# One kernel, four small edits: diagonal products on TensorE for the last three pairs, freed banks, another output order, two front steps swapped

## The chip, the cores and the metric

The kernel runs on one core of one Trainium2 chip. A core has five engines that run their own instruction streams and meet at semaphores: TensorE (PE; its weight loads are listed apart as PEld), VectorE (DVE), ScalarE (ACT), GpSimd (POOL) and SyncE (SP), which only issues transfers here. The metric is the device time of one execution in microseconds. A profiled execution also has a span, from its first to its last instruction.

## The reference, cut to what matters

```python
# x (64, 64, 256) f32, cond_512 (64, 128), H = 64, D = 256, C = 128
dg = conditions @ down_gamma;  db = conditions @ down_beta
ug = conditions @ up_gamma;    ub = conditions @ up_beta
w_down = down_project[None] * dg[:, None, :] + db[:, None, :]
down = jnp.einsum('bsd,bdh->bsh', hidden_states, w_down)
act = relu(down)
w_up = up_project[None] * ug[:, None, :] + ub[:, None, :]
up = jnp.einsum('bsh,bhd->bsd', act, w_up)
return up + hidden_states          # and the caller adds x once more: x + (up + x)
```

The kernel never builds the per-row weights. For a row of x it computes `x @ down_project`, scales by dg, and adds `sum(x) * db`; after the relu it computes `act @ up_project`, multiplies by ug, adds `sum(act) * ub`, and adds 2x.

## The kernel before, in words

x is laid out as 128 partitions (64 batch rows times two halves of the sequence) by 32 tiles of 256 values. Two tiles make a pair; there are 16 pairs (0 to 15) in ten groups of sizes 1, 1, 2, 2, 2, 2, 2, 2, 1, 1. Everything is float32. Group g passes through these steps:

- `transpose_x` (L323, instruction at L333): TensorE transposes its tiles into the two `xT_ps` banks; it waits for the group's slice of x and for the copy of the group before.
- `move_xT` (L172, L177): ScalarE copies `xT_ps` to SBUF.
- `down` (L338, L350): products with `down_project` and with ones (the row sum) into bank `g % 2` of `down_ps`.
- `scale_down` (L236, L243) on VectorE multiplies by dg and db, `add_down` (L137, L142) on GpSimd adds the halves, `relu` (L181, L185) on ScalarE makes `act`.
- `up` (L355, L368): for each pair n, two products of 257 columns into half `n % 2` of `up_ps`. The 257th column is `sum(act)`.
- `multiply_ug` (L252, L257) on VectorE, in place in PSUM; `move_sum` (L188, L192) on ScalarE copies the sum out; `add_x` (L260, L263) on VectorE writes `2x + product` to `out_sb`; `scale_ub` (L194, L201) on ScalarE makes `ub * sum(act)` in two halves; `add_ub` (L145, L149) on GpSimd adds it. Pair 15 alone has its ub part added by VectorE (L267, L270).
- SyncE issues the transfer of a group to DRAM (L127) once `out_ready` says that GpSimd is done with it.

The order on each engine is written out by hand in the loops at the end of each engine's function; every engine runs strictly in that order. Because `up_ps` holds two pairs, the up product of pair n waits for `add_x` of pair n - 2 (`resid_ready`, L365). The six warm-up products at L301 only keep TensorE busy at the start.

## Time and profile before

| | |
|---|---|
| three timed runs | 49.66, 47.96, 49.62 us; median 49.62 |
| the profiled execution | 47.71 us, span 45.7 us |
| mean granted TensorE clock | 0.91 of 2.4 GHz |
| TensorE busy | 35.4 us (77%) |
| VectorE, ScalarE, GpSimd busy | 28.5, 27.5, 25.4 us |

The shares are means over the whole span. The first 9 us wait for inputs, the middle is one engine at its limit, and the last 8 us are a chain through several engines and the transfers, so the table says little until the stretches are read one by one. The span ends when the last output transfer has landed. In the lists below every line begins with a start time in microseconds from the span's beginning; an idle time in brackets is the engine's wait just before, with what ended it.

### The profile page before, as it was taken

The page shows a single profiled execution, that of the slowest core. Times are in us where ns is not written, and L with a number is a line of the kernel's source. Part 1 is how long each engine was busy: PE and PEld are TensorE (multiplying, and loading weights), DVE is VectorE, ACT ScalarE, POOL GpSimd, SP SyncE. Part 2 cuts the span into 40 slices and gives each one's busy share as a digit, 9 for nine tenths or more (in the row PEclk, how much of TensorE's full clock was granted, in tenths as well). Part 3 has the DMA queues.
Part 4 walks back from the last instruction along what each step waited for, and adds up shares of the span by engine and source line. Part 5 has one row for each costly group of instructions (what it writes and reads, how often), then busy time and mean ns, then how long its engine had stood idle before and what let it go on. Part 6 is the DMA issues. An engine that isn't in the chain of part 4 may idle for free.

```text
span 45.7 us, 1059 instructions
## 1 busy us (share of the span) xinstructions
PE 35.4 (77%) x375; PEld 25.5 (56%) x375; DVE 28.5 (62%) x50; ACT 27.5 (60%) x68; POOL 25.4 (56%) x31
## 2 busy tenths in 40 slices
PE   0999999569999999999999999999997239300000
PEld 0997896058865856766766766748875036000000
DVE  2002033420874757989989989999879993898000
ACT  0390503408089288489999999869959489380000
POOL 3200002100300980970998998998998999989100
PEclk9999999999999999999999999999999985555555
DMA  0397989999999935005000560550650640644891
GB/s 0 77 270 204 322 228 312 333 319 362 376 402 423 393 133 226 23 38 192 14 0 0 204 255 7 226 233 0 255 204 14 280 179 0 262 197 168 324 384 48
DMA packets 3973, 9.01 MB, mean 197 GB/s; under 512 B 960, under 2 KB 1408, under 8 KB 3968
## 3 DMA queue, kind: packets, MB, share of 16 engines
q1 hardware_dynamic: 3584, 8.75, 52.1%
q10 hardware_dynamic: 384, 0.20, 1.7%
q8 instruction: 3, 0.05, 0.4%
q14 instruction: 2, 0.02, 0.1%
HBM read 4.75 MB, written 4.19 MB: 196 GB/s over the span
## 4 chain that ended last, share of the span: by engine, by line
PE 44%; DMA 12%; DVE 10%; SPq 6%; issue 5%; ACT 5%; POOL 4%; POOLq 3%; ACTq 1%
PE down_ps L350 21%; PE up_ps L368 18%; DMA x_sb<-in_x 12%; DVE up_ps L257 6%; PE xT_ps L333 6%; ACT ub_part L201 3%; POOLq L37 3%; DVE out_sb L263 3%; POOL out_sb L149 3%; SPq L119 3%; SPq L113 2%; DVE scaled L243 2%; ACT act L185 2%; POOL down_sum L142 2%; SPq L116 1%
## 5 line engine op out<-in xcount | busy, mean ns | idle before, releaser
L149 POOL TENSOR_TENSOR out_sb<-out_sb,ub_part 128x512 f32<-128x512 f32 x15 | 19.1, 1273 | 6.3 <-ACT ub_part L201 6.1
L201 ACT ACTIVATE ub_part<-ugb,act_sum 128x256 f32<-128x256 f32 x30 | 12.9, 495 | 0.0
L177 ACT ACTIVATE xT<-xT_ps 128x1024 f32<-128x1024 f32 (+1 forms) x10 | 8.5, 854 | 5.4 <-PE xT_ps L333 5.4
L368 PE MATMUL up_ps<-up_sb,act 64*128 64x257 f32 x64 | 10.3, 438 | 1.9 <-DVE out_sb L263 1.8
L142 POOL TENSOR_TENSOR down_sum<-scaled 128x256 f32<-128x256 f32 (+1 forms) x10 | 6.2, 621 | 9.9 <-DVE scaled L243 9.9
L257 DVE TENSOR_TENSOR up_ps<-up_ps,ugb 128x512 f32<-128x512 f32 x16 | 10.6, 696 | 1.2 <-PE up_ps L368 1.1
L263 DVE SCALAR_TENSOR_TENSOR out_sb<-x_sb,up_ps 128x512 f32<-128x512 f32 x16 | 10.7, 681 | 1.0 <-ACT act_sum L192 0.9
L350 PE MATMUL down_ps<-xT,dp_sb 128*64 128x256 f32 (+1 forms) x80 | 9.5, 362 | 0.0
L243 DVE TENSOR_TENSOR scaled<-down_ps,coef 128x512 f32<-128x512 f32 (+1 forms) x10 | 5.8, 584 | 5.2 <-PE down_ps L350 4.9
L368 PEld LDWEIGHTS up_ps<-up_sb,act 64*128 64x128 f32 x64 | 5.8, 196 | 5.6 <-ACT act L185 4.9
L350 PE MATMUL down_ps<-xT,ones 128*64 128x256 f32 (+1 forms) x80 | 8.8, 341 | 0.0
L333 PEld LDWEIGHTS xT_ps<-ident,x_sb 64*128 64x128 f32 x128 | 5.6, 143 | 2.6 <-DMA x_sb<-in_x 1.8
L333 PE MATMUL xT_ps<-ident,x_sb 64*128 64x64 f32 x128 | 6.1, 229 | 0.9 <-DMA x_sb<-in_x 0.9
L350 PEld LDWEIGHTS down_ps<-xT,ones 128*64 128x64 f32 x80 | 5.6, 143 | 1.7
L350 PEld LDWEIGHTS down_ps<-xT,dp_sb 128*64 128x64 f32 x80 | 5.0, 144 | 1.6
L192 ACT ACTIVATE act_sum<-up_ps 128x2 f32<-128x2 f32 x16 | 2.7, 170 | 4.7 <-DVE up_ps L257 4.6
L185 ACT ACTIVATE act<-down_sum 128x256 f32<-128x256 f32 (+1 forms) x10 | 3.7, 373 | 1.4 <-POOL down_sum L142 1.0
L301 PE MATMUL down_ps<-warm_sb 128*128 128x128 f32 x12 | 2.9, 435 | 1.1 <-DVE warm_sb L225 1.1
L301 PEld LDWEIGHTS down_ps<-warm_sb 128*128 128x128 f32 x12 | 2.6, 330 | 1.1 <-DVE warm_sb L225 1.1
L168 ACT ACT_TABLE_LOAD x1 | 1.3, 1283 | 1.9 <-issue 1.9
L230 DVE COPY condT<-up_ps 128x128 f32<-128x128 f32 x1 | 0.3, 292 | 3.2 <-PE up_ps L306 3.2
L250 DVE COPY ugb<-up_ps 128x512 f32<-128x512 f32 x1 | 0.7, 691 | 1.0 <-PE up_ps L319 1.0
(18 smaller groups left out, 6.5 us busy)
## 6 DMA issues: line engine op xcount, KB each, us to landing
x_sb<-in_x SPq DMA_DIRECT2D x6, 512.0 KB, 8.1
out<-out_sb SPq DMA_DIRECT2D x6, 512.0 KB, 2.6
x_sb<-in_x SPq DMA_DIRECT2D x4, 256.0 KB, 7.4
out<-out_sb SPq DMA_DIRECT2D x4, 256.0 KB, 2.4
up_sb<-in_L_cond_up_project ACTq DMA_DIRECT2D x2, 64.0 KB, 3.7
up_cond<-in_L_cond_up_gamma SPq DMA_DIRECT2D x1, 128.0 KB, 3.6
up_cond<-in_L_cond_up_beta SPq DMA_DIRECT2D x1, 128.0 KB, 3.7
dp_sb<-in_L_cond_down_project SPq DMA_DIRECT2D x1, 64.0 KB, 3.0
```

Of the source, the lines that this page charges most:

```text
L142: nc.gpsimd.tensor_tensor(down_sum[:, g % 2, 0:cols], scaled[:, g % 2, 0:cols], scaled[:, g % 2, cols:2 * cols], ALU.add).then_inc(down_su ...
L149: nc.gpsimd.tensor_tensor(out_sb[:, tiles, :], out_sb[:, tiles, :], ub_part[:, n % 4], ALU.add).then_inc(out_ready, 1)
L177: nc.scalar.activation(xT[:, g % 2, 0:2 * cols].rearrange("d (m r p) -> d r m p", r=2, p=HALF), xT_ps[:, :, 0:cols].rearrange("d r (m p) - ...
L185: nc.scalar.activation(act[:, g % 2, 0:SIZES[g]].rearrange("h a p -> h (a p)"), down_sum[:, g % 2, 0:SIZES[g] * P], ACT.Relu).then_inc(act ...
L201: nc.scalar.activation(ub_part[:, n % 4, j, :], ugb[:, 1, :], ACT.Copy, scale=act_sum[:, n % 4, j:j + 1]).then_inc(ub_part_ready, 1)
L243: nc.vector.tensor_tensor(scaled[:, g % 2, 0:2 * cols].rearrange("h (k a p) -> h k a p", k=2, p=P), down_ps[:, g % 2, 0:2 * cols].rearrang ...
L257: nc.vector.tensor_tensor(block_ps, block_ps, ugb[:, 0, :].unsqueeze(1).to_broadcast([P, 2, D]), ALU.mult).then_inc(ug_part_ready, 1)
L263: nc.vector.scalar_tensor_tensor(out=out_sb[:, tiles, :], in0=x_sb[:, tiles, :], scalar=2.0, in1=up_ps[:, n % 2, :, 0:D], op0=ALU.mult, op ...
L301: mm(down_ps[:, 0, 0:P], warm_sb[:, :], warm_sb[:, :], start=True, stop=True)
L333: last = nc.tensor.transpose(xT_ps[:, r, at:at + HALF], x_sb[rows, 2 * FIRST[g] + i, c * P:(c + 1) * P], ident[rows, rows])
L350: last = mm(down_ps[j * H:(j + 1) * H, g % 2, k * pairs * P:(k + 1) * pairs * P], dp_sb[:, c, :] if k == 0 else ones[:, :], chunks[:, c, : ...
L368: last = mm(up_ps[:, n % 2, j, 0:D + 1], act[rows, g % 2, n - FIRST[g], :], up_sb[rows, :], start=True, stop=True)
```

## The change

For the last three pairs (13, 14, 15; `LATE = 3`) TensorE builds the rest of the result in a bank of its own: a product of the matrix `twice` (2 on the diagonal) with x, and on top of it, for each tile, a product of a diagonal matrix of `sum(act)` with the broadcast ub. ScalarE makes these diagonals (`make_diag`) in place of `scale_ub`; VectorE multiplies by ug into `out_sb` and then adds the bank (`add_rest`). Pair 12's up product goes to the `xT_ps` banks, which are free by then, and the halves of `up_ps` shift by one for the pairs behind it. SyncE sends pair 14 ahead of pairs 12 and 13, and ScalarE's queue sends pair 15. On TensorE, group 1's down product moves ahead of group 2's transposes, and group 1's up product ahead of group 2's down product. GpSimd takes both last down sums ahead of pair 10's addition.

```diff
 LAST = NP - 1
+LATE = 3
 WARM = 6
...
         ident = sbuf("ident", [P, P])
+        twice = sbuf("twice", [P, P])
+        sum_diag = sbuf("sum_diag", [P, LATE, 2, P])
         warm_sb = sbuf("warm_sb", [P, P])
...
         ug_part_ready = sem("ug_part_ready")
-        ub_added = sem("ub_added")
+        sum_diag_ready = sem("sum_diag_ready")
+        rest_ps_ready = sem("rest_ps_ready")
         resid_ready = sem("resid_ready")
         out_ready = sem("out_ready")
+        def up_banks(n):
+            if n == NP - 4:
+                return xT_ps[:, :, :]
+            if n == LAST:
+                return up_ps[:, 0]
+            return up_ps[:, (n if n < NP - 4 else n + 1) % 2]
+        def rest_bank(n):
+            if n == LAST:
+                return up_ps[:, 1, 0, :]
+            return down_ps[:, n - (NP - LATE), :]
...
-            for g in range(NG):
+            for g in range(NG - 3):
                 tiles = tiles_of(FIRST[g], SIZES[g])
-                if g < NG - 1:
-                    sp.wait_ge(out_ready, FIRST[g + 1])
-                else:
-                    sp.wait_ge(resid_ready, NP)
+                sp.wait_ge(out_ready, FIRST[g + 1])
                 sp.dma_start(out_rows[:, tiles, :], out_sb[:, tiles, :]).then_inc(out_done, 16)
+            tiles = tiles_of(LAST - 1, 1)
+            sp.wait_ge(resid_ready, NP - 1)
+            sp.dma_start(out_rows[:, tiles, :], out_sb[:, tiles, :]).then_inc(out_done, 16)
+            tiles = tiles_of(FIRST[NG - 3], SIZES[NG - 3])
+            sp.wait_ge(out_ready, NP - LATE)
+            sp.dma_start(out_rows[:, tiles, :], out_sb[:, tiles, :]).then_inc(out_done, 16)
             sp.wait_ge(out_done, 16 * NG)
...
                                     base=0, pattern=[[-1, P]], channel_multiplier=1).then_inc(ident_ready, 1)
+            nc.gpsimd.memset(twice[:, :], 0.0).then_inc(zeroed, 1)
+            pool.wait_ge(zeroed, 2)
+            nc.gpsimd.affine_select(out=twice[:, :], in_=twice[:, :], compare_op=ALU.not_equal, fill=2.0,
+                                    base=0, pattern=[[-1, P]], channel_multiplier=1).then_inc(twice_ready, 1)
...
             add_down(1)
-            for s in range(NG - 1):
+            for s in range(NG - 4):
                 add_ub(FIRST[s])
-                if s + 2 < NG - 1:
-                    add_down(s + 2)
-                if s == NG - 4:
-                    add_down(NG - 1)
+                add_down(s + 2)
                 for n in range(FIRST[s] + 1, FIRST[s + 1]):
                     add_ub(n)
+            add_down(NG - 2)
+            add_down(NG - 1)
+            for n in range(FIRST[NG - 4], NP - LATE):
+                add_ub(n)
...
                     act_e.wait_ge(ub_part_ready, 2 * (n - 3))
-                nc.scalar.activation(act_sum[:, n % 4, :], up_ps[:, n % 2, :, D], ACT.Copy).then_inc(act_sum_ready, 1)
+                nc.scalar.activation(act_sum[:, n % 4, :], up_banks(n)[:, :, D], ACT.Copy).then_inc(act_sum_ready, 1)
...
+            def make_diag(n):
+                act_e.wait_ge(act_sum_ready, n + 1)
+                for j in range(2):
+                    nc.scalar.activation(sum_diag[:, n - (NP - LATE), j, :], ident[:, :], ACT.Copy,
+                                         scale=act_sum[:, n % 4, j:j + 1]).then_inc(sum_diag_ready, 1)
             move_xT(0)
...
             move_xT(2)
-            for s in range(NG - 2):
+            for s in range(NG - 3):
                 move_sum(FIRST[s])
...
                 relu(s + 1)
-                if s == NG - 3:
-                    relu(NG - 1)
                 for n in range(FIRST[s], FIRST[s + 1]):
                     scale_ub(n)
+            relu(NG - 2)
+            relu(NG - 1)
+            move_sum(LAST - 3)
+            move_sum(LAST - 2)
+            make_diag(LAST - 2)
             move_sum(LAST - 1)
+            scale_ub(LAST - 3)
             move_sum(LAST)
-            scale_ub(LAST - 1)
+            make_diag(LAST - 1)
+            make_diag(LAST)
+            tiles = tiles_of(LAST, 1)
+            act_e.wait_ge(resid_ready, NP)
+            act_e.dma_start(out_rows[:, tiles, :], out_sb[:, tiles, :]).then_inc(out_done, 16)
...
                     dve.wait_ge(ugb_ready, 1)
-                block_ps = up_ps[:, n % 2, :, 0:D]
-                nc.vector.tensor_tensor(block_ps, block_ps, ugb[:, 0, :].unsqueeze(1).to_broadcast([P, 2, D]),
+                block_ps = up_banks(n)[:, :, 0:D]
+                product = block_ps if n < NP - LATE else out_sb[:, tiles_of(n, 1), :]
+                nc.vector.tensor_tensor(product, block_ps, ugb[:, 0, :].unsqueeze(1).to_broadcast([P, 2, D]),
                                         ALU.mult).then_inc(ug_part_ready, 1)
...
                 nc.vector.scalar_tensor_tensor(out=out_sb[:, tiles, :], in0=x_sb[:, tiles, :], scalar=2.0,
-                                               in1=up_ps[:, n % 2, :, 0:D],
+                                               in1=up_banks(n)[:, :, 0:D],
                                                op0=ALU.mult, op1=ALU.add).then_inc(resid_ready, 1)
-            def add_ub(n):
-                dve.wait_ge(act_sum_ready, n + 1)
-                for j in range(2):
-                    nc.vector.scalar_tensor_tensor(out=up_ps[:, n % 2, j, 0:D], in0=ugb[:, 1, :],
-                                                   scalar=act_sum[:, n % 4, j:j + 1], in1=up_ps[:, n % 2, j, 0:D],
-                                                   op0=ALU.mult, op1=ALU.add).then_inc(ub_added, 1)
-                dve.wait_ge(ub_added, 2)
+            def add_rest(n):
+                dve.wait_ge(ug_part_ready, n + 1)
+                dve.wait_ge(rest_ps_ready, n - (NP - LATE) + 1)
+                tiles = tiles_of(n, 1)
+                nc.vector.tensor_tensor(out_sb[:, tiles, :], rest_bank(n).rearrange("p (j d) -> p j d", j=2),
+                                        out_sb[:, tiles, :], ALU.add).then_inc(resid_ready, 1)
...
             scale_down(1)
-            for s in range(NG - 2):
+            for s in range(NG - 4):
                 pairs = range(FIRST[s], FIRST[s + 1])
...
                     multiply_ug(n)
-                if s == NG - 4:
-                    scale_down(NG - 2)
                 for n in pairs:
                     add_x(n)
-                if s < NG - 4:
-                    scale_down(s + 2)
-                if s == NG - 4:
-                    scale_down(NG - 1)
+                scale_down(s + 2)
+            multiply_ug(LAST - 5)
+            multiply_ug(LAST - 4)
+            scale_down(NG - 2)
+            add_x(LAST - 5)
+            scale_down(NG - 1)
+            add_x(LAST - 4)
+            multiply_ug(LAST - 3)
+            multiply_ug(LAST - 2)
             multiply_ug(LAST - 1)
+            add_x(LAST - 3)
             multiply_ug(LAST)
-            add_x(LAST - 1)
-            add_ub(LAST)
-            add_x(LAST)
+            for n in range(NP - LATE, NP):
+                add_rest(n)
...
                         pe.wait_ge(ugb_ready, 1)
-                    if n >= 2:
+                    if 2 <= n < NP - 4:
                         pe.wait_ge(resid_ready, n - 1)
+                    if n == NP - 4:
+                        pe.wait_ge(xT_ready, NG)
+                    if NP - 4 < n < LAST:
+                        pe.wait_ge(resid_ready, n - 2)
+                    if n == LAST:
+                        pe.wait_ge(ug_part_ready, LAST - 1)
+                        pe.wait_ge(act_sum_ready, LAST - 1)
                     for j in range(2):
                         rows = slice(j * H, (j + 1) * H)
-                        last = mm(up_ps[:, n % 2, j, 0:D + 1], act[rows, g % 2, n - FIRST[g], :], up_sb[rows, :],
+                        last = mm(up_banks(n)[:, j, 0:D + 1], act[rows, g % 2, n - FIRST[g], :], up_sb[rows, :],
                                   start=True, stop=True)
                     last.then_inc(up_ps_ready, 1)
+            def start_rest(n):
+                if n == NP - LATE:
+                    pe.wait_ge(twice_ready, 1)
+                if n < LAST:
+                    pe.wait_ge(scaled_ready, NG - LAST + n + 1)
+                else:
+                    pe.wait_ge(ug_part_ready, LAST)
+                    pe.wait_ge(act_sum_ready, LAST)
+                tiles = tiles_of(n, 1)
+                mm(rest_bank(n), twice[:, :], x_sb[:, tiles, :].rearrange("p j d -> p (j d)"), start=True, stop=False)
+            def end_rest(n):
+                at = n - (NP - LATE)
+                pe.wait_ge(sum_diag_ready, 2 * (at + 1))
+                for j in range(2):
+                    last = mm(rest_bank(n)[:, j * D:(j + 1) * D], sum_diag[:, at, j, :], ugb[:, 1, :],
+                              start=False, stop=j == 1)
+                last.then_inc(rest_ps_ready, 1)
...
             ugb_rows()
-            for s in range(NG):
-                if s + 2 < NG:
-                    transpose_x(s + 2)
-                if s + 1 < NG - 1:
-                    down(s + 1)
-                if s == NG - 3:
-                    down(NG - 1)
+            down(1)
+            transpose_x(2)
+            up(0)
+            transpose_x(3)
+            up(1)
+            down(2)
+            for s in range(2, NG - 3):
+                transpose_x(s + 2)
+                down(s + 1)
                 up(s)
+            transpose_x(NG - 1)
+            down(NG - 2)
+            down(NG - 1)
+            up(NG - 3)
+            start_rest(LAST - 2)
+            up(NG - 2)
+            start_rest(LAST - 1)
+            up(NG - 1)
+            end_rest(LAST - 2)
+            start_rest(LAST)
+            end_rest(LAST - 1)
+            end_rest(LAST)
```

On TensorE near the start, before (x16 is one group's transposes; `down_ps` rows are down products, `up_ps` rows up products of one pair):

```order
L319 MATMUL up_ps<-up_cond,condT 128x512
L333 MATMUL xT_ps<-ident,x_sb 128x64 x16
L350 MATMUL down_ps<-xT,dp_sb 64x128 x4
L350 MATMUL down_ps<-xT,ones 64x128 x4
L368 MATMUL up_ps<-up_sb,act 128x257 x2
L333 MATMUL xT_ps<-ident,x_sb 128x64 x16
L350 MATMUL down_ps<-xT,dp_sb 64x256 x4
L350 MATMUL down_ps<-xT,ones 64x256 x4
L368 MATMUL up_ps<-up_sb,act 128x257 x2
```

and now:

```order
L363 MATMUL up_ps<-up_cond,condT 128x512
L394 MATMUL down_ps<-xT,dp_sb 64x128 x4
L394 MATMUL down_ps<-xT,ones 64x128 x4
L377 MATMUL xT_ps<-ident,x_sb 128x64 x16
L419 MATMUL up_ps<-up_sb,act 128x257 x2
L377 MATMUL xT_ps<-ident,x_sb 128x64 x16
L419 MATMUL up_ps<-up_sb,act 128x257 x2
L394 MATMUL down_ps<-xT,dp_sb 64x256 x4
L394 MATMUL down_ps<-xT,ones 64x256 x4
```

Group 1's down products (64x128) stand ahead of group 2's transposes, and its up product stands two rows ahead of where it was, before group 2's down products (64x256).

On ScalarE at the same place, now; the L204 rows are the copies of `xT_ps`, L212 the relus, L219 the sums, L228 the ub parts:

```order
L204 ACTIVATE xT<-xT_ps 128x2x4x64 x2
L212 ACTIVATE act<-down_sum 128x128
L204 ACTIVATE xT<-xT_ps 128x2x8x64
L219 ACTIVATE act_sum<-up_ps 128x2
L204 ACTIVATE xT<-xT_ps 128x2x8x64
L212 ACTIVATE act<-down_sum 128x128
L228 ACTIVATE ub_part<-ugb,act_sum 128x256 x2
L219 ACTIVATE act_sum<-up_ps 128x2
L204 ACTIVATE xT<-xT_ps 128x2x8x64
L212 ACTIVATE act<-down_sum 128x256
```

Nothing moved here: the relu of group 1 (second L212 row) still stands behind the copy of group 3's transposes (the third L204 row).

On TensorE at the end, now, from the down products of group 9 (L432 is the product with `twice`, L438 the ones with the diagonals):

```order
L394 MATMUL down_ps<-xT,dp_sb 64x128 x4
L394 MATMUL down_ps<-xT,ones 64x128 x4
L419 MATMUL xT_ps<-up_sb,act 128x257 x2
L419 MATMUL up_ps<-up_sb,act 128x257 x2
L432 MATMUL down_ps<-x_sb,twice 128x512
L419 MATMUL up_ps<-up_sb,act 128x257 x2
L432 MATMUL down_ps<-x_sb,twice 128x512
L419 MATMUL up_ps<-up_sb,act 128x257 x2
L438 MATMUL down_ps<-ugb,sum_diag 128x256 x2
L432 MATMUL up_ps<-x_sb,twice 128x512
L438 MATMUL down_ps<-ugb,sum_diag 128x256 x2
L438 MATMUL up_ps<-ugb,sum_diag 128x256 x2
```

Before, a single row, `L368 ... x8`, stood behind the down products. The three L432 and six L438 products are new, and pair 14's rest is complete one row before the last.

## Rows read from the trace of the kernel before

**Rows 1.** The chain that ended last, TensorE's groups: start us, us, what.

```profile
17.41 1.14 PE up_ps L368 x8
...
20.92 1.07 PE up_ps L368 x8
...
24.36 1.07 PE up_ps L368 x8
```

**Rows 2.** The timeline of TensorE's matmuls, 7 to 15 us: start, duration, instructions.

```profile
7.52 1.12 PE L319 MATMUL up_ps<-up_cond,condT 128*128 128x512 f32 x2
...
9.57 0.71 PE L333 MATMUL xT_ps<-ident,x_sb 64*128 64x64 f32 x16 [0.93 <-DMA x_sb<-in_x]
...
10.21 0.66 PE L350 MATMUL down_ps<-xT,dp_sb 128*64 128x128 f32 x8
...
11.24 0.70 PE L368 MATMUL up_ps<-up_sb,act 64*128 64x257 f32 x4
...
12.36 1.08 PE L350 MATMUL down_ps<-xT,dp_sb 128*64 128x256 f32 x8
...
14.24 0.70 PE L368 MATMUL up_ps<-up_sb,act 64*128 64x257 f32 x4
...
14.78 0.66 PE L333 MATMUL xT_ps<-ident,x_sb 64*128 64x64 f32 x16
```

**Rows 3.** The timeline of ScalarE, 10 to 17 us.

```profile
10.32 1.03 ACT L177 ACTIVATE xT<-xT_ps 128x1024 f32<-128x1024 f32 x1 [1.78 <-PE xT_ps L333]
...
13.71 0.30 ACT L185 ACTIVATE act<-down_sum 128x128 f32<-128x128 f32 x1
...
15.79 1.02 ACT L177 ACTIVATE xT<-xT_ps 128x1024 f32<-128x1024 f32 x1
...
16.95 0.42 ACT L185 ACTIVATE act<-down_sum 128x256 f32<-128x256 f32 x1
```

**Rows 4.** The timeline of VectorE, 14 to 16 us.

```profile
14.36 0.69 DVE L243 TENSOR_TENSOR scaled<-down_ps,coef 128x512 f32<-128x512 f32 x1 [0.74 <-PE down_ps L350]
...
14.99 0.70 DVE L257 TENSOR_TENSOR up_ps<-up_ps,ugb 128x512 f32<-128x512 f32 x1
```

**Rows 5.** The timeline of GpSimd, at 16 us.

```profile
16.18 0.73 POOL L142 TENSOR_TENSOR down_sum<-scaled 128x256 f32<-128x256 f32 x1
```

**Rows 6.** The timeline of TensorE's matmuls, 33 to 41 us.

```profile
33.67 0.64 PE L350 MATMUL down_ps<-xT,ones 128*64 128x128 f32 x8
...
34.53 1.21 PE L368 MATMUL up_ps<-up_sb,act 64*128 64x257 f32 x8 [0.23 <-DVE out_sb L263]
...
37.30 1.98 PE L368 MATMUL up_ps<-up_sb,act 64*128 64x257 f32 x8 [1.56 <-DVE out_sb L263]
```

**Rows 7.** The timeline of VectorE, 35 to 43 us.

```profile
35.27 1.30 DVE L257 TENSOR_TENSOR up_ps<-up_ps,ugb 128x512 f32<-128x512 f32 x2
...
41.43 0.69 DVE L263 SCALAR_TENSOR_TENSOR out_sb<-x_sb,up_ps 128x512 f32<-128x512 f32 x1
```

**Rows 8.** Tile up_ps (ns min/median/max), then the timeline of the ugb product's loads.

```profile
L368 PE MATMUL up_ps<-up_sb,act x64: 377/377/687, 11.2 to 38.7; 64*128 64x257 f32 x64
...
L319 PE MATMUL up_ps<-up_cond,condT x2: 592/644/697, 7.5 to 8.1; 128*128 128x512 f32 x2
...
7.51 0.30 PEld L319 LDWEIGHTS up_ps<-up_cond,condT 128*128 128x128 f32 x2
...
7.52 0.70 PE L319 MATMUL up_ps<-up_cond,condT 128*128 128x512 f32 x1
```

**Rows 9.** Stretches: busy us of PE, PEld, DVE, ACT, POOL, then clock, DMA share, GB/s.

```profile
34.10:37.50 3.40, 1.61 (x14) 0.86 (x12) 3.40 (x7) 2.58 (x10) 3.25 (x5) 0.99 0.40 159
...
37.50:37.60 0.10, 0.10 (x2) 0.10 (x2) 0.10 (x1) 0.10 (x2) 0.10 (x1) 0.50 0.00 0
```

**Rows 10.** SyncE's last issues, then the same stretches at the end.

```profile
42.47 0.82 SPq L127 DMA_DIRECT2D out<-out_sb  x2
...
43.20:44.80 1.60, 0.00 (x0) 0.00 (x0) 0.00 (x0) 0.00 (x0) 0.00 (x0) 0.50 0.89 332
```

More of the change, by code:

```diff
@@ L81, in adapter_kernel @@
         warm_ready = sem("warm_ready")
+        twice_ready = sem("twice_ready")
         ones_ready = sem("ones_ready")
```

## The prediction

> **What bounds the kernel now.** I read the page first, then the chain of waits, then each engine in time order for the two stretches that the diff touches (7 to 19 us and 33 to 46 us), then the clock and transfer rates. I write T, D and U for a group's transposes (L333), down products (L350) and up products (L368); T4 is group 4's, but U12 is the up product of pair 12. From 17.4 us the chain is TensorE alone, one group after the other down to D9: an up product starts at 20.92 and the next at 24.36, 3.44 us per two-pair group [rows 1]. So whatever delays U2 (17.41) delays everything up to D9, and nothing between gives it back.
>
> Ahead of that TensorE waits twice. It finishes the ugb product at 8.64 and waits for the third slice of x until 9.57; it waits again before U2, whose relu ends at 17.37 [rows 1, 2, 3]. The tail is another regime. D9 ends at 34.31, U12 starts at 34.53, and U14 starts only at 37.30, after 1.56 us idle, because its bank is still being read [rows 6]. There the clock has fallen: in 34.1 to 37.5 TensorE was busy 1.61 us of 3.4, and from 37.5 it is at 0.50, 1.2 GHz [rows 9]. U14 and U15 then take 1.98 us, where eight such records took 1.07 to 1.14 at 2.4 GHz [rows 1, 6]. VectorE finishes at 42.12 [rows 7], SyncE issues the last two transfers at 42.47, their bytes pass between 43.2 and 44.8, and the span ends at 45.7 [rows 10].
>
> **The front, step by step.** D1 moves ahead of T2. Its two batches take 1.03 us (10.21 to 11.24) and fit the wait for x: 8.5 to 9.6. T2 starts with its data as before, so U0 starts at 10.2 instead of 11.24 [rows 2]. Next, T3 writes the bank that ScalarE's copy of T2 reads until 11.35 [rows 3]. It starts at 11.4, hardly earlier than before: about 0.65 us idle.
>
> The second swap is what costs. U1 now stands ahead of D2. U1 needs relu(1), and on ScalarE relu(1) still stands behind the copy of T3. T3 takes 0.66, so that copy runs 12.1 to 13.1 (1.03 as the T2 copy), the relu (0.30) ends at 13.4, U1 runs 13.45 to 14.0, and D2 starts at 13.95 instead of 12.36 [rows 2, 3]. Before, D2's 1.88 us covered just this wait; now nothing does. U1 (0.54) is behind us then, so T4 starts at 15.85 instead of 14.78: 1.05 us late.
>
> That lateness grows by one more queue. On VectorE scale(2) stands ahead of multiply(1), which starts 0.63 behind it [rows 4]. D2's results now end at 15.95; scale starts at 16.0, the multiply runs 16.6 to 17.3, the copy of T4 starts 0.10 behind it as before (15.69 to 15.79) and ends at 18.4, and relu(2) behind it ends at about 18.7 [rows 3, 4]. Before, relu(2) waited only for GpSimd's sum, which ended at 16.91 [rows 5]. U2 starts at 18.7 instead of 17.41: **+1.3 us**, bounded by +1.0 (only the T4 delay) and +1.4. From there to D9 nothing changed in what TensorE executes, so the 1.3 stays.
>
> **The tail**, told on the old time axis, to which the 1.3 is added at the end. U12 goes to a freed bank and starts as D9 ends, 34.3; U13 follows. Removed are the 1.56 us wait and, since TensorE is now busy throughout, the fall of the clock. Removed also are three times two ub scalings of ScalarE, two GpSimd additions (beside other work, worth nothing) and, from VectorE's last pair, the two-part ub addition and one multiply-add; three plain additions replace them.
>
> Added on TensorE: three twice-x products of 512 columns and six diagonal products of 256. Here a matmul is two records. A 512-column record lasts at least 592 ns, a 257-column one 377 [rows 8]: 255 columns cost 215 ns, so 512 stream in 0.43 and 256 in 0.216. D2's 16 records of 256 columns, two side by side, took 1.88, that is 0.235 a step [rows 2]. I take 0.88 for a twice-x product (bounds 0.86, and 1.06 from the two starts about 0.53 apart in the ugb product's 1.12 us less the 0.59 of its last record) and 0.97 for a pair of diagonals (bounds 0.86 and 1.25, the latter with that same 0.1 per record). At the low clock both would double, as the up products nearly did.
>
> A rule of the skill speaks against the middle value. In the ugb product both weight loads were over at 7.81, while its first matmul record ran from 7.52 to 8.22 on the same 128 rows [rows 8]: the second load was hidden. The Trainium skill (TensorE: Matmul & The Clock Gate, "The mechanism" in Part 3) has loads overlap running matmuls only when the row group differs. By that rule each added record would pay its load as well; here the trace disagrees, for one load, so I price it as a rival and not in the sum.
>
> Pair 14's result then waits for U12 to U15 (4 x 0.54 = 2.15), three twice-x products (2.65) and two diagonal pairs (1.95): 6.75, from 34.3 to 41.05, plus 0.15 for the last record to end, 41.2. The other engines keep up: multiply(12) and (13) end at 36.57 as before [rows 7], the four 128-column diagonals of ScalarE (0.30 each, as the relu of that size [rows 3]) are ready before 40. VectorE's addition (0.70) ends at 41.9. The last pair's diagonals follow, and its addition ends about 1.0 later, at 42.9, later than 42.12 before.
>
> The transfers decide the end. SyncE now waits for pair 14 **before** it issues group 7 (512 KB), so pairs 12 to 15, 1 MB, all start after 41.95; before, 512 KB were left at 42.47. Those took from there 3.23 us to the span's end, of which 1.4 us streaming (0.89 of the 1.6 us from 43.2) [rows 10]. Another 512 KB costs 1.3 to 1.4 more: 41.95 + 3.23 + 1.35 = 46.5 against 45.7, **+0.8**. The last pair alone (issued on ScalarE's queue at 42.95) would end at 42.95 + 3.23 = 46.2 at the latest, so it hides behind the 46.5. With the price bounds (minus 0.15; plus 0.54 and 0.56 on this path) the tail is +0.6 to +1.9.
>
> The second diagonal matrix that GpSimd makes at the start is first read past 33 us, and the DMA issue added on ScalarE has nothing behind it. Both cost zero; without that cover the matrix would cost GpSimd one fill and one select.
>
> **Sum:** 1.3 + 0.8 = 2.1 us. The profiled execution took 47.71 us (span 45.7), so its like gives **49.8**. The three timed runs before have a median of 49.62, 1.9 above it, with one at 47.96; what their other two did in that time the profile cannot show. On the median I forecast 49.62 + 2.1 = **51.7 us**. A measurement of this kernel tells about 2% from no change, so "same" is 48.6 to 50.6.
>
> **Rivals.**
> - *Forecast*, 50%: 51.7, own range 49.8 (the median falls on the short kind of run) to 52.8.
> - *The wait for x was what made the long runs long* (not slower). Place: 8.64 to 9.57. If in those runs that idle stretch took the clock, D1 inside it keeps the clock up, and the 1.9 us go: 51.7 - 1.9 = 49.8, within 2%. It decides if the clock is 1.0 throughout and the runs bunch near 49.8. For it: a 1.56 us wait did take the clock later on. Against: the new kernel idles longer, 0.65 + 1.4 + 0.4 us, right behind. 17%.
> - *The front swap is harmless*: U1's wait is shorter than I read, because the copy of T3 is not the last thing relu(1) waits for. Then only +0.8: 50.4. Against it stands ScalarE's order. 8%.
> - *Both at once*: no front cost, and a tail without low clock where the long runs had one earlier: 49.62 + 0.8 - 1.9 = 48.5, faster. 9%.
> - *The new stalls take the clock in the front.* TensorE idles some 2.0 us of the 2.7 from 10.8 to 13.45, more than the 1.8 us of 3.4 before the fall in the tail [rows 9]. At the low clock work takes 1.98/1.07 = 1.85 times as long; through half a group to a whole one that is 1.5 to 2.9 us: 53.2 to 54.6. 13%. The Trainium skill (same page, "HAM oscillation — how this bites in real kernels") warns of stalls between bursts that throttle the array again; the tail of this trace agrees.
> - *Loads not hidden*, the skill's rule above: ahead of pair 14's result stand 14 added records (three twice-x products, two diagonal pairs). A load of that shape took up to 0.19 us, half of 0.30 at the least [rows 8]: 14 x 0.15 to 0.19 = 2.1 to 2.7, so 53.8 to 54.4. 3%.
>
> **Numbers.** Slower by over 2%: 46 of the forecast's 50, all of the last two, 1 of the harmless swap: 0.63. Same: 4 + 13 + 7 = 0.24. Faster: 9 + 4 = 0.13. Range: 49.0 leaves out the lower one in ten, 53.9 the upper.
>
> **What would show it.** Right: TensorE idle about 0.65 us before T3 and 1.4 before U1, released by ScalarE's relu; U2 near 18.7; a clock of 1.0 through the tail; twice-x products 0.43 to 0.45 us a record; a transfer share near 1.0 for 2.6 us at the end, with three issues within 1.2 us. Wrong: U1 starting before 12.5; the clock at 0.50 anywhere before 35; diagonals released by ScalarE instead of following TensorE; transfers ending less than 0.5 us apart from the last issue's own 3.2 us.

## The result, and the profile after

| | before | changed |
|---|---|---|
| median of 4 runs | 49.03 us (47.96 to 49.66) | 52.17 us (51.05 to 53.38) |
| profiled execution | 47.71 us, span 45.7 | 52.81 us, span 50.9 |
| mean granted clock | 0.91 | 0.937 |
| TensorE busy | 35.4 us | 42.3 us |

The change makes the kernel slower: 1.064 times the time before, 95% interval 1.033 to 1.095. The forecast of 51.7 us lies 0.5 from the median and its range holds it. Part of that nearness is luck: the forecast started from 49.62, the median of three runs, where the four give 49.03, and its step of 2.1 us is 3.1 between the medians, so a start 0.6 too high made up for part of a step 1.0 too small. The ratio compares only the two shortest executions of each kernel (47.96 and 48.44, 51.05 and 51.52); the profiled one of the changed kernel is not among them, and 1.6 us of its span come from a low clock, as shown next.

TensorE's matmuls in the front, after (start, duration, engine, line, out<-in, count, idle and releaser):

```profile
8.66 0.66 PE L394 MATMUL down_ps<-xT,dp_sb 128*64 128x128 f32 x8
...
9.69 0.71 PE L377 MATMUL xT_ps<-ident,x_sb 64*128 64x64 f32 x16
...
11.61 0.72 PE L377 MATMUL xT_ps<-ident,x_sb 64*128 64x64 f32 x16 [0.72 <-ACT xT L204]
13.64 1.15 PE L419 MATMUL up_ps<-up_sb,act 64*128 64x257 f32 x4 [1.31 <-ACT act L212]
14.71 1.97 PE L394 MATMUL down_ps<-xT,dp_sb 128*64 128x256 f32 x8
...
17.79 0.71 PE L377 MATMUL xT_ps<-ident,x_sb 64*128 64x64 f32 x16
...
20.69 1.14 PE L419 MATMUL up_ps<-up_sb,act 64*128 64x257 f32 x8 [0.31 <-ACT act L212]
```

and the two rows of ScalarE that matter there, the copy of T3 and relu(1):

```profile
12.36 1.02 ACT L204 ACTIVATE xT<-xT_ps 128x1024 f32<-128x1024 f32 x1 [0.52 <-PE xT_ps L377]
13.28 0.30 ACT L212 ACTIVATE act<-down_sum 128x128 f32<-128x128 f32 x1
```

D1 (8.66) stands where TensorE used to wait for x, and T2 follows it at 9.69 without a wait (9.57 in [rows 2]). TensorE idles 0.72 us before T3, released by ScalarE's copy, and 1.31 before U1, released by relu(1), which runs straight behind the copy. U2 starts at 20.69 instead of 17.41 [rows 1]. Not all of that is waiting: U1 takes 1.07 us to the next start and D2 3.08, where they took 0.54 and 1.88 [rows 2].

Busy time of PE, PEld, DVE, ACT and POOL in three stretches, then the clock, the share of the transfer engines and GB/s:

```profile
10.50:13.60 3.10, 1.10 (x20) 0.61 (x16) 1.39 (x2) 2.38 (x5) 0.26 (x1) 1.00 1.02 407
13.90:17.10 3.20, 3.20 (x16) 1.60 (x16) 0.00 (x0) 0.48 (x2) 1.26 (x1) 0.50 0.85 325
...
40.00:43.00 3.00, 3.00 (x15) 1.54 (x12) 1.98 (x3) 1.91 (x8) 2.30 (x3) 1.00 0.36 142
```

The second row is the reason: from 13.8 to 17.1 us the granted clock is 0.50 (1.2 GHz), right behind the two stalls, in which TensorE was busy 1.10 of 3.10 us (first row). In the tail (last row) it now stays at 1.00, where before it fell at 37.5 [rows 9].

TensorE's tail, after (the first row is the end of D9, the second U12):

```profile
36.94 0.64 PE L394 MATMUL down_ps<-xT,ones 128*64 128x128 f32 x8
37.51 0.70 PE L419 MATMUL xT_ps<-up_sb,act 64*128 64x257 f32 x4
...
38.58 1.13 PE L432 MATMUL down_ps<-x_sb,twice 128*128 128x512 f32 x2
39.63 0.70 PE L419 MATMUL up_ps<-up_sb,act 64*128 64x257 f32 x4
40.27 1.13 PE L432 MATMUL down_ps<-x_sb,twice 128*128 128x512 f32 x2
...
44.65 1.03 PE L438 MATMUL up_ps<-ugb,sum_diag 128*128 128x256 f32 x4
```

and the end, VectorE's addition of pair 14, and of the three issues behind it the first and the last (the one between, group 7, starts at 46.01), with the transfers' shares as above:

```profile
44.92 0.69 DVE L313 TENSOR_TENSOR out_sb<-down_ps,out_sb 128x512 f32<-128x512 f32 x1 [1.03 <-PE down_ps L438]
45.64 0.33 SPq L146 DMA_DIRECT2D out<-out_sb  x1
...
46.51 0.36 ACTq L262 DMA_DIRECT2D out<-out_sb  x1
```

```profile
46.80:47.00 0.20, 0.00 (x0) 0.00 (x0) 0.00 (x0) 0.00 (x0) 0.00 (x0) 1.00 1.10 410
...
49.60:50.00 0.40, 0.00 (x0) 0.00 (x0) 0.00 (x0) 0.00 (x0) 0.00 (x0) 0.50 0.07 26
```

Behind the full stream the transfers trickle on until 50.0 at a share of 0.07 (last row), about one engine of the sixteen. From D9's end (37.58) to the span's end 13.3 us pass; before it was 45.7 - 34.31 = 11.4 [rows 6]. The tail costs +1.9 us, more than twice what I had put down.

### The profile page after: what moved, and what is told of

The parts are those of the page before. It is cut to its first block, busy times and chain, and to the rows that moved or that the text cites. A ratio compares the mean times of both kernels' runs of the same rounds, so it can differ in the third digit from the quotient of the medians.

```text
span 50.9 us, 1096 instructions
## 1 busy us (share of the span) xinstructions
PE 42.3 (83%) x393; PEld 28.8 (57%) x393; DVE 27.8 (55%) x48; ACT 27.4 (54%) x70; POOL 23.4 (46%) x31
## 4 chain that ended last, share of the span: by engine, by line
PE 77%; issue 5%; DVE 4%; ACT 4%; DVEq 0%
PE down_ps L394 30%; PE up_ps L419 16%; PE xT_ps L377 8%; PE down_ps L345 6%; PE down_ps L432 4%; PE down_ps L438 4%; ACT xT L204 2%; PE up_ps L357 2%; PE up_ps L363 2%; PE up_ps L438 2%; PE up_ps L432 2%; ACT act L212 1%; DVE out_sb L313 1%; DVE scaled L284 1%; PE xT_ps L419 1%
## 5 line engine op out<-in xcount | busy, mean ns | idle before, releaser
L175 POOL TENSOR_TENSOR out_sb<-out_sb,ub_part 128x512 f32<-128x512 f32 x13 | 16.6, 1277 | 8.5 <-ACT ub_part L228 8.5
L204 ACT ACTIVATE xT<-xT_ps 128x1024 f32<-128x1024 f32 (+1 forms) x10 | 8.5, 855 | 6.0 <-PE xT_ps L377 6.0
L228 ACT ACTIVATE ub_part<-ugb,act_sum 128x256 f32<-128x256 f32 x26 | 11.2, 497 | 0.0
L419 PE MATMUL up_ps<-up_sb,act 64*128 64x257 f32 x60 | 9.5, 423 | 1.6 <-ACT act L212 1.6
L394 PE MATMUL down_ps<-xT,dp_sb 128*64 128x256 f32 (+1 forms) x80 | 10.4, 388 | 0.0
L394 PE MATMUL down_ps<-xT,ones 128*64 128x256 f32 (+1 forms) x80 | 9.3, 355 | 0.0
L305 DVE SCALAR_TENSOR_TENSOR out_sb<-x_sb,up_ps 128x512 f32<-128x512 f32 x12 | 8.1, 682 | 0.9 <-ACT act_sum L219 0.9
L299 DVE TENSOR_TENSOR up_ps<-up_ps,ugb 128x512 f32<-128x512 f32 x12 | 7.9, 695 | 1.0 <-PE up_ps L419 1.0
L419 PEld LDWEIGHTS up_ps<-up_sb,act 64*128 64x128 f32 x60 | 5.2, 191 | 5.5 <-ACT act L212 4.5
L219 ACT ACTIVATE act_sum<-up_ps 128x2 f32<-128x2 f32 x15 | 2.6, 171 | 7.4 <-DVE up_ps L299 5.8
L212 ACT ACTIVATE act<-down_sum 128x256 f32<-128x256 f32 (+1 forms) x10 | 3.6, 371 | 1.2 <-POOL down_sum L168 1.0
L299 DVE TENSOR_TENSOR out_sb<-up_ps,ugb 128x512 f32<-128x512 f32 x3 | 2.1, 688 | 1.0 <-PE up_ps L419 1.0
L432 PE MATMUL down_ps<-x_sb,twice 128*128 128x512 f32 x4 | 2.3, 644 | 0.0
```

The source lines that it names most:

```text
L175: nc.gpsimd.tensor_tensor(out_sb[:, tiles, :], out_sb[:, tiles, :], ub_part[:, n % 4], ALU.add).then_inc(out_ready, 1)
L204: nc.scalar.activation(xT[:, g % 2, 0:2 * cols].rearrange("d (m r p) -> d r m p", r=2, p=HALF), xT_ps[:, :, 0:cols].rearrange("d r (m p) - ...
L228: nc.scalar.activation(ub_part[:, n % 4, j, :], ugb[:, 1, :], ACT.Copy, scale=act_sum[:, n % 4, j:j + 1]).then_inc(ub_part_ready, 1)
L299: nc.vector.tensor_tensor(product, block_ps, ugb[:, 0, :].unsqueeze(1).to_broadcast([P, 2, D]), ALU.mult).then_inc(ug_part_ready, 1)
L305: nc.vector.scalar_tensor_tensor(out=out_sb[:, tiles, :], in0=x_sb[:, tiles, :], scalar=2.0, in1=up_banks(n)[:, :, 0:D], op0=ALU.mult, op1 ...
L394: last = mm(down_ps[j * H:(j + 1) * H, g % 2, k * pairs * P:(k + 1) * pairs * P], dp_sb[:, c, :] if k == 0 else ones[:, :], chunks[:, c, : ...
```

## The experiments

The start of T2 differs between executions, mostly because the third slice of x arrives at a different time: 9.06 to 10.65 us in the profiled executions here. It shifts everything behind it. So I read the profiles from T2's start: "to U2" is from there to U2, "to the end" to the span's end. One thing this leaves out: in the changed kernel, e8_fill and e9_two T2 starts as D1 ends, with no wait for x (9.69 to 9.84), so there D1 may itself have held T2 back; what D1 gains is the number below only where x arrives later than D1 ends. Each kernel was timed beside the kernel before on the same chip. "To U2" and "to the end" rest on one trace each, a ratio is missing where the record has none, and the intervals of e5_tail and e7b_spq are wide.

| kernel | T2 | to U2 | to the end | median, before beside it | ratio (95%) |
|---|---|---|---|---|---|
| before | 9.57 | 7.84 | 36.1 | | |
| changed | 9.69 | 11.00 | 41.2 | 52.17, 49.03 | 1.064 (1.033 to 1.095) |
| e1_front | 9.97 | 9.35 | 37.2 | 50.04, 47.92 | 1.045 (1.036 to 1.054) |
| e2_d1 | 10.65 | 7.44 | 35.7 | 47.43, 47.92 | 0.999 (0.992 to 1.007) |
| e3_u1 | 10.14 | 11.54 | 39.5 | 50.25, 47.92 | |
| e4_relu | 9.88 | 7.83 | 35.8 | 48.16, 47.92 | 0.997 (0.988 to 1.005) |
| e8_fill | 9.84 | 9.36 | 37.3 | 49.25, 47.69 | 1.050 (1.043 to 1.056) |
| e5_tail | 9.09 | 7.84 | 38.0 | 50.00, 47.95 | 1.043 (1.022 to 1.063) |
| e6_order | 10.39 | 7.85 | 36.8 | 48.89, 47.95 | |
| e7_spq | 9.38 | 7.85 | 36.8 | 49.02, 47.95 | |
| e7b_spq | 9.06 | 7.85 | 38.0 | 50.23, 47.95 | 1.044 (1.021 to 1.067) |
| e10_group | 9.77 | 7.84 | 37.0 | 48.53, 47.69 | 1.031 (1.019 to 1.043) |
| e9_two | 9.83 | 7.45 | 35.7 | 47.62, 47.69 | 1.012 (1.001 to 1.023) |
| e11_long | 10.43 | 7.87 | 35.9 | 48.48, 48.14 | |

**e1_front, both front swaps alone.**

```diff
-            for s in range(NG):
+            down(1)
+            transpose_x(2)
+            up(0)
+            transpose_x(3)
+            up(1)
+            down(2)
+            for s in range(2, NG):
```

> The kernel before with both front steps swapped and nothing else. My theory (U1 waits for relu(1), which stands behind the copy of T3 on ScalarE, and nothing covers the wait): TensorE idle 0.7 us before T3 and 1.3 before U1, U2 at 18.7 to 18.9 instead of 17.41, time +1.3 to +1.5 us where the clock stays at 1.0; where the stall takes the clock (as in the profiled execution of the changed kernel, 13.8 to 17.1 us at 0.50) another 1.8, +3.1 to +3.3, in about half the executions. Rival (front harmless, the whole loss is in the tail): within 0.3 us of before.

TensorE's matmuls, e1_front:

```profile
11.89 0.71 PE L333 MATMUL xT_ps<-ident,x_sb 64*128 64x64 f32 x16 [0.72 <-ACT xT L177]
13.91 0.70 PE L368 MATMUL up_ps<-up_sb,act 64*128 64x257 f32 x4 [1.31 <-ACT act L185]
...
19.32 1.14 PE L368 MATMUL up_ps<-up_sb,act 64*128 64x257 f32 x8 [0.31 <-ACT act L185]
```

To U2 +1.5 us with the clock at 1.0: the stalls are the changed kernel's, 0.72 and 1.31. To the end only +1.1, since in this execution the clock fell later in the tail and its U14 and U15 took 1.30 us instead of 1.98 [rows 6]; 0.4 us of that reached the end. The rival "harmless front" is out. Median +2.1 us.

**e2_d1 and e3_u1, the two swaps apart.** In e2_d1 `up(1)` follows `down(2)`; in e3_u1 `down(1)` follows `transpose_x(2)`.

```diff
 e2_d1              e3_u1
+down(1)           +transpose_x(2)
+transpose_x(2)    +down(1)
+up(0)             +up(0)
+transpose_x(3)    +transpose_x(3)
+down(2)           +up(1)
+up(1)             +down(2)
```

> Only D1 ahead of T2. My theory: D1 fits the wait for x, D2 starts at 12.1 instead of 12.36 and U2 at 17.0 instead of 17.4, so -0.4 us, and no idle stretch over 0.8 us, so the clock stays at 1.0 in the front. Rival (the copy of T2 and the chain through ScalarE set U2 anyway): 0.0. A third: the long runs of before come from a clock that falls in the wait for x; then the spread of the runs shrinks here and the median falls by up to 1.5 us.

> Only U1 ahead of D2, D1 where it was. My theory: U1 at 14.05, D2 at 14.6, U2 at about 19.4, +2.0 us with the clock at 1.0, more where it falls; so the U1 swap carries more than the whole front loss and D1 gives 0.6 of it back. Rival (both swaps share the loss): +0.7.

T2 and U2 in e2_d1:

```profile
10.65 0.72 PE L333 MATMUL xT_ps<-ident,x_sb 64*128 64x64 f32 x16 [1.13 <-DMA x_sb<-in_x]
...
18.09 1.14 PE L368 MATMUL up_ps<-up_sb,act 64*128 64x257 f32 x8
```

U1, D2's first half and U2 in e3_u1:

```profile
14.63 0.71 PE L368 MATMUL up_ps<-up_sb,act 64*128 64x257 f32 x4 [1.63 <-ACT act L185]
15.27 1.97 PE L350 MATMUL down_ps<-xT,dp_sb 128*64 128x256 f32 x8
...
21.68 1.14 PE L368 MATMUL up_ps<-up_sb,act 64*128 64x257 f32 x8 [0.31 <-ACT act L185]
```

D1 ahead of T2 is a small gain here, where TensorE still waits 1.13 us for x behind it: 7.44 instead of 7.84 to U2, the 0.4 expected. On the time it doesn't show (0.999). U1 ahead of D2 carries the loss: it starts 1.63 us late, and then D2's two halves take 1.97 and 1.82 us at the low clock that followed here too (0.50 from 15.2 to 18.6). To U2 +3.7; U1 took 0.64 and D2 3.51 to the next start, so D2 alone holds 1.6 of it, and what is left, 2.1, is the 2.0 expected. The third theory of e2_d1, that the spread of before comes from a clock that falls in the wait for x, has no support: with D1 in that wait the ten runs still go from 46.73 to 48.33, and in e11_long TensorE waited 1.93 us there at a granted clock of 1.00.

**e4_relu, the cause taken away.** e1_front, and on ScalarE:

```diff
                 move_sum(FIRST[s])
+                if s == 0:
+                    relu(1)
                 if s + 3 < NG:
                     move_xT(s + 3)
...
-                relu(s + 1)
+                if s > 0:
+                    relu(s + 1)
```

> Both front swaps, and on ScalarE relu(1) moved ahead of the copy of T3. My theory (the queue behind which relu(1) stands is the cause): U1 starts right behind T3 at 12.1, U2 at 17.4 to 17.5, time within 0.3 us of before, no fall of the clock in the front. Rival (U1 waits for something else, such as GpSimd's sum): U1 still after 13.3 and +1.3 us.

```profile
12.32 0.69 PE L371 MATMUL up_ps<-up_sb,act 64*128 64x257 f32 x4
12.94 1.08 PE L353 MATMUL down_ps<-xT,dp_sb 128*64 128x256 f32 x8
...
17.71 1.14 PE L371 MATMUL up_ps<-up_sb,act 64*128 64x257 f32 x8 [0.30 <-ACT act L185]
```

U1 follows T3 without a wait, and U2 is back at 7.83 us. One instruction's place in ScalarE's queue is the whole 1.5 us that the front lost against before. It does not bring D1's gain back: U2 still waits 0.30 us for relu(2), and e2_d1 (7.44) stays 0.4 ahead.

**e8_fill, the stalls kept but filled.** e1_front with `fill(2)` ahead of `transpose_x(3)` and `fill(5)` ahead of `up(1)`:

```diff
+            def fill(times):
+                pe.wait_ge(scaled_ready, 1)
+                for _ in range(times):
+                    mm(down_ps[:, 0, 0:P], warm_sb[:, :], warm_sb[:, :], start=True, stop=True)
```

> e1_front (both front swaps) with idle work: TensorE multiplies the warm-up block into a free bank twice ahead of T3 and five times ahead of U1, so that it is busy in the two stalls; the results are read by nobody. Theory (the stalls cost 1.5 us by themselves, and in some executions the clock besides): the clock stays at 1.0 in the front in every execution, the time stays at +1.1 to +1.5 over before, no fall as in e3_u1. If the added products delay T3 or U1, +0.1 to +0.3. Rival (the stalls cost only through the clock): 0.

```profile
12.41 1.38 PE L375 MATMUL down_ps<-warm_sb 128*128 128x128 f32 x10
13.79 0.70 PE L368 MATMUL up_ps<-up_sb,act 64*128 64x257 f32 x4
...
19.20 1.14 PE L368 MATMUL up_ps<-up_sb,act 64*128 64x257 f32 x8 [0.31 <-ACT act L185]
```

The filling changes no wait (to U2 9.36, as 9.35), and its six runs lie between 49.04 and 49.42 us, while the six of e1_front go from 49.36 to 50.80. So the stalls cost 1.5 us by themselves. That the filling takes away a fall of the clock, and with it the longer runs, fits the falls seen behind the stalls in the changed kernel and e3_u1, but is not shown: the one trace of e1_front has no such fall to take away, the two kernels were timed on different chips, and their ratios (1.050 and 1.045) do not tell them apart.

**e5_tail, the tail alone.** The changed kernel with the front order of before.

> The changed kernel with the front order of before: the tail alone. From the changed kernel's trace (D9's end to the span's end took 13.3 us there, 11.4 before) I expect +1.9 us, the clock at 1.0 through the tail and no run far above the others. Rival (the prediction's own term): +0.8. Of the 1.9 I put 0.4 to TensorE (a product with full-row weights behind one with half-row weights and back costs 0.15 each), 0.7 to the last transfer on ScalarE's queue, 0.8 to the megabyte held back.

Pair 14's addition, and SyncE's issues of pair 14 and of group 7:

```profile
41.16 0.69 DVE L313 TENSOR_TENSOR out_sb<-down_ps,out_sb 128x512 f32<-128x512 f32 x1 [1.03 <-PE down_ps L438]
41.88 0.33 SPq L146 DMA_DIRECT2D out<-out_sb  x1
...
42.26 0.43 SPq L149 DMA_DIRECT2D out<-out_sb  x1
```

To the end 38.0 instead of 36.1: +1.9 us, as expected from the trace, and the prediction's 0.8 is refuted. The front's +1.5 to U2 (e1_front) and this make 3.4; the +1.1 of e1_front's end is not the term to add, as it holds a gain in the old tail. The changed kernel's trace gives 41.2 - 36.1 - 1.6 for the low clock = 3.5, and the ratio of 1.064 is 3.1, with an interval of 1.6 to 4.6.

**e6_order, group 7 ahead of pair 14.**

```diff
-            tiles = tiles_of(LAST - 1, 1)
-            sp.wait_ge(resid_ready, NP - 1)
-            sp.dma_start(out_rows[:, tiles, :], out_sb[:, tiles, :]).then_inc(out_done, 16)
             tiles = tiles_of(FIRST[NG - 3], SIZES[NG - 3])
             sp.wait_ge(out_ready, NP - LATE)
+            sp.wait_ge(resid_ready, NP - LATE + 1)
             sp.dma_start(out_rows[:, tiles, :], out_sb[:, tiles, :]).then_inc(out_done, 16)
+            tiles = tiles_of(LAST - 1, 1)
+            sp.wait_ge(resid_ready, NP - 1)
+            sp.dma_start(out_rows[:, tiles, :], out_sb[:, tiles, :]).then_inc(out_done, 16)
```

> As e5_tail, but SyncE issues group 7 (512 KB, ready some 1.7 us earlier) ahead of pair 14; the last pair still goes out on ScalarE's queue. Theory (held-back megabyte): -0.8 to -1.2 us against e5_tail, about +0.8 over before. Rival (the last queue's slow landing decides alone): within 0.3 of e5_tail.

```profile
41.53 0.33 SPq L147 DMA_DIRECT2D out<-out_sb  x1
...
43.19 0.33 SPq L150 DMA_DIRECT2D out<-out_sb  x1
...
44.06 0.35 ACTq L263 DMA_DIRECT2D out<-out_sb  x1
```

Group 7 goes out at 41.53, 1.66 us ahead of pair 14 (T2 is 1.3 later here than in e5_tail). To the end 36.8: -1.2 us; the medians differ by 1.1. Holding back a finished half megabyte behind a wait for a smaller piece is the largest single term of the tail.

**e7_spq and e7b_spq, the last pair on SyncE's queue**, in the order of e6_order and of e5_tail:

```diff
 (ScalarE)
-            act_e.dma_start(out_rows[:, tiles, :], out_sb[:, tiles, :]).then_inc(out_done, 16)
 (SyncE, as its last issue)
+            sp.wait_ge(resid_ready, NP)
+            sp.dma_start(out_rows[:, tiles, :], out_sb[:, tiles, :]).then_inc(out_done, 16)
```

> As e6_order, and the last pair is issued by SyncE too. If the queue of ScalarE lands its transfer late (4.0 us from issue in the changed kernel's trace against 2.5 for the same size on SyncE's), -0.5 to -0.7 us against e6_order; if the 4.0 is only the megabyte ahead of it, 0.0, or +0.1 for the issue behind the other.

> As e5_tail with its order, but the last pair issued by SyncE as third. By the slow queue: -0.7 against e5_tail, and transfers end in one piece instead of trickling for 0.7 us. By the bandwidth alone: 0.0.

36.8 and 38.0, each the same as its partner. My theory of a slow queue falls. The 4.0 us from issue to landing of that transfer were the bytes ahead of it: in e6_order, with group 7 gone out earlier, the same transfer on ScalarE's queue lands 2.7 us after its issue. The trickle at the end is there on either queue.

**e10_group, like products side by side.**

```diff
             start_rest(LAST - 2)
-            up(NG - 2)
             start_rest(LAST - 1)
+            up(NG - 2)
             up(NG - 1)
```

> e6_order with the twice-x products of pairs 13 and 14 next to each other. Theory (a product with full-row weights next to one with half-row weights pays some 0.15 to 0.2 us for its load, next to its own kind nothing): the first of the two takes 0.86 to 0.9 instead of 1.05 us, U14 to U15 0.54 instead of 0.64 and 1.05; TensorE is through 0.3 us earlier, but U14 starts 0.6 later and so do multiply(14) and the diagonals, so -0.2 to 0.0 us. Rival (1.05 is what such a product costs): both take 1.05.

```profile
35.50 1.98 PE L433 MATMUL down_ps<-x_sb,twice 128*128 128x512 f32 x4
37.41 1.14 PE L420 MATMUL up_ps<-up_sb,act 64*128 64x257 f32 x8
38.48 1.13 PE L439 MATMUL down_ps<-ugb,sum_diag 128*128 128x256 f32 x4
...
40.89 1.13 PE L439 MATMUL down_ps<-ugb,sum_diag 128*128 128x256 f32 x4 [0.42 <-ACT sum_diag L235]
```

The two twice-x products take 1.91 us together (35.50 to 37.41), where in the changed kernel each took 1.05; U14 and U15 take 1.07 instead of 0.64 and 0.63. So next to its own kind a twice-x product costs 0.86, between half-row up products 1.05. That the weight load is what costs it shows in the changed kernel's loads, ahead of pair 14's twice-x product (40.27 among the matmuls) and of pair 15's (42.93):

```profile
40.27 0.30 PEld L432 LDWEIGHTS down_ps<-x_sb,twice 128*128 128x128 f32 x2 [0.33 <-issue]
...
42.71 0.41 PEld L432 LDWEIGHTS up_ps<-x_sb,twice 128*128 128x128 f32 x2
```

Behind a half-row product the load starts with its product, behind a full-row one 0.22 us ahead of it. The time to the end grew by 0.2 all the same. The second pair of diagonals (40.89) waited 0.42 us for ScalarE, because everything from multiply(14) on came later.

**e9_two, what I would have carried over.** D1 ahead of T2 alone, `LATE = 2`, pair 13's product and add_x by way of `out_sb`, and the last four pairs sent singly:

```diff
-LATE = 3
+LATE = 2
...
+            for pair, ready, count in ((LAST - 3, out_ready, NP - 3), (LAST - 1, resid_ready, NP - 1),
+                                       (LAST - 2, out_ready, NP - 2)):
+                tiles = tiles_of(pair, 1)
+                sp.wait_ge(ready, count)
+                sp.dma_start(out_rows[:, tiles, :], out_sb[:, tiles, :]).then_inc(out_done, 16)
...
-                product = block_ps if n < NP - LATE else out_sb[:, tiles_of(n, 1), :]
+                product = block_ps if n < NP - 3 else out_sb[:, tiles_of(n, 1), :]
```

> What I would carry over: D1 ahead of T2 alone; diagonals for the last two pairs only; pair 12 in the freed bank; pair 13's product goes to out_sb, so that its bank is free early, and its ub part stays with ScalarE and GpSimd; the last four pairs are sent singly, each as soon as it is ready. Expected from the traces so far: D1 -0.4; TensorE busy 1.9 us less than in e6_order; the last addition near 41 on before's axis and the last bytes 1.4 us earlier; -1.6 to -2.0 us against before, about 46.0, the clock at 1.0 until TensorE is through. If GpSimd's last addition ends later than 41.3, -1.0.

Missed: to the end -0.4 us, all of it D1's; on the time no gain (1.012, 1.001 to 1.023). The last issue starts at 41.61, 1.5 us earlier than before from T2's start, but 3.9 us pass from it to the end, where before it was 2.9; for the last 0.8 us of its transfers, 43.9 to 44.7, their share is only 0.05 to 0.07, as at the end of the changed kernel. GpSimd's three additions and VectorE's add_x of pair 13:

```profile
35.52 3.73 POOL L172 TENSOR_TENSOR out_sb<-out_sb,ub_part 128x512 f32<-128x512 f32 x3
...
38.18 1.62 DVE L302 SCALAR_TENSOR_TENSOR out_sb<-x_sb,out_sb 128x512 f32<-128x512 f32 x1
```

An add_x that read PSUM took 0.69 us [rows 7]; this one has both inputs in SBUF and took 1.62, until 0.55 us after GpSimd's addition ended at 39.25. The Trainium skill (SBUF — State Buffer, "SBUF: two separate sides") says that VectorE and GpSimd share a port pair as an exclusive lock, which a VectorE operation with two SBUF inputs needs against a GpSimd operation that reads SBUF. By that rule it works only when GpSimd is done; the trace agrees, as the 0.55 us behind GpSimd's end are most of the 0.69 that an add_x takes alone.

**e11_long, is the lone transfer engine TensorE's doing?** The kernel before with products behind the last up product:

```diff
+            pe.wait_ge(xT_ready, NG)
+            for _ in range(10):
+                mm(xT_ps[:, 0, 0:2 * P], warm_sb[:, :], x_sb[:, 0, :], start=True, stop=True)
```

> The kernel before, unchanged, with ten products of 256 columns behind TensorE's last up product, which nobody reads or waits for (40 more records, about as many as the change adds). In every kernel with the changed tail, one of the 16 transfer engines goes on alone for 0.7 us behind the others at the end (10 to 31 GB/s); in none with the old tail. If a longer TensorE program, or TensorE busy up to the end, does that, it shows here too and the time is +0.5 to +0.7 us. If it belongs to the changed order or places of the transfers or of the writes to out_sb: no trickle, time within 0.2 us of before. The clock should fall as in the kernel before, or later.

```profile
39.00:42.00 3.00, 3.00 (x16) 2.38 (x15) 2.97 (x6) 2.10 (x7) 2.94 (x4) 1.00 0.44 178
45.00:45.20 0.20, 0.00 (x0) 0.00 (x0) 0.00 (x0) 0.00 (x0) 0.00 (x0) 1.00 1.05 410
```

No trickle: the transfers run at full rate past 45 us and stop at 45.4. So neither the longer program nor a TensorE busy up to 44.0 makes it. The clock stayed at 1.0 to the end here, and to the end it took 35.9 us against 36.1: keeping the clock in the old tail is worth 0.2 to 0.3 us, no more; GpSimd's four additions in a row (5.05 us) end at 43.1 there, after VectorE.

## Why the prediction was right, and where it missed

- *D1 fits the wait for x*: right in e2_d1, which gains the 0.4 us. "T2 starts with its data" held in e1_front, e2_d1 and e4_relu (waits of 0.31, 1.13 and 0.31 us behind D1), not in the changed kernel, where T2 started as D1 ended.
- *U1 waits behind relu(1), which stands behind the copy of T3; +1.3 to U2*: right in every place (idle 0.65 and 1.4 forecast, 0.72 and 1.31 found), +1.5 in e1_front at full clock, 0.1 above its bound of 1.4. Shown by e4_relu, which moves that relu and nothing else.
- *From U2 to D9 nothing comes back*: in the changed kernel U2 to D9's end took 16.89 us, before 34.31 - 17.41 = 16.90.
- *TensorE's clock in the tail stays up*: right. On the old tail that is worth 0.2 to 0.3 us (e11_long).
- *GpSimd's additions are worth nothing*: not quite. The issue of pair 14 at 42.47 waited for GpSimd's addition of that pair, which ended at 42.43 (41.17 + 1.26), behind VectorE's 42.12; what the removal was worth by itself no run shows.
- *The rival that the stalls take the clock* (13%) took place in the profiled execution: U1 and D2 took 4.15 us to T4 instead of 0.64 and 1.88 (e1_front), +1.6; its price had been put at 1.5 to 2.9. It is also one of the prediction's own signs of being wrong, a clock of 0.50 before 35. The slowdown does not need it: e1_front's front at full clock and e5_tail's tail add to 3.4. Whether it took place in the other three executions no trace shows.
- *The tail, +0.8*: this is the term that was mis-sized; it is +1.9 (e5_tail). Two pieces. First, TensorE: pair 14's addition ends 8.03 us after D9 (45.61 - 37.58), forecast 7.6 (41.9 - 34.3): +0.4. I priced every twice-x product at 0.88; at the border to products of the other row shape it is 1.05, and the up products there 0.64 (e10_group shows both prices). The upper bound, 1.06, was the right row. Second, the transfers: from SyncE's issue to the end 5.26 us, forecast 4.6: +0.7. The megabyte streamed as expected (46.4 to 49.2); behind it something like one transfer engine goes on alone, at 10 to 31 GB/s, until 50.0. The prediction had no term for that, and its bounds for the second half megabyte, 1.3 to 1.4, left no room for it. That the tail still ended within +0.6 to +1.9 is luck: the room came from TensorE's upper prices (0.54 and 0.56 above the middle), of which it used 0.4. The lower end was also added wrongly: 3 x 0.02 and 2 x 0.11 are 0.28, not 0.15.
- *The held-back megabyte decides the end*: right, and e6_order prices it at 1.2 us.
- *The wait for x made the long runs long* (17%): wrong as to the clock, which is 1.00 through that wait in every trace. What varies there is when T2 can start (9.06 to 10.65 us), which D1 can't bring forward; that this makes the long runs long fits the traces, but only one execution of each kernel has one.

## What to carry to other kernels

Before a step is moved ahead on one engine, follow its input back through the queues of the others: an instruction that "needs little" is as late as everything ahead of it there, and the work it overtook was its cover. Work that is ready to leave should be issued before any wait for something that is not, above all where transfers set the end. And products whose weights fill all rows should stand together, apart from half-row ones, as long as nothing waits for the half-row ones: in e10_group TensorE saved 0.4 us by it and the end came 0.2 later.

## What the runs showed of the hardware that I had not expected

- Weight loads of full-row products are hidden among their own kind (a product of 512 columns every 0.86 us) and cost about 0.1 us at each border to half-row products (1.05 us with two borders). The Trainium skill (TensorE: Matmul & The Clock Gate, "The mechanism") has in one place loads overlap only where the row group differs, in another also where they go to a background weight buffer. Here they overlap where it doesn't differ, and show where it changes, so the first cannot be the whole rule; the measurement decides.
- In all seven kernels with the changed tail the transfers trickle on for 0.6 to 1.0 us at the end, with a share of 0.03 to 0.09, about one engine of sixteen (0.06); in the seven with the old tail this lasts 0.2 us at most. It is not ScalarE's queue (e7_spq), not the megabyte (e7_spq sends it in the old order), not TensorE (e11_long). The cause stays open.
- Two stalls of 0.72 and 1.31 us within 3 us were followed by the low clock for 3.3 us in one execution, and by nothing in another of the same front (e1_front). One stall of 1.63 us was followed by it in e3_u1. Seven products of idle work in the stalls moved nothing else.
